# Ids in SBUF and an early residual of tile 0 at the start; another order of squares, additions and stores at the end

**Profiler page.** How to read it: one execution, slowest core, us unless ns; L and a number is a source line. 1 busy time by engine, 2 the same in 40 slices (tenths; PEclk the granted TensorE clock), 3 DMA queues, 4 the chain that set the end, 5 groups by cost and what they waited for, 6 DMA issues and landing times.

```text
span 938.5 us, 15150 instructions
## 1 busy us (share of the span) xinstructions
PE 914.9 (97%) x4884; PEld 789.7 (84%) x4884; DVE 576.1 (61%) x898; ACT 355.9 (38%) x694; POOL 317.9 (34%) x317
## 2 busy tenths in 40 slices
PE   6969999999999999999999999999999999999996
PEld 5858888888888888888888888888888888888885
DVE  4995555656555657555656555656556666556664
ACT  4443432433433443433343333343433343334342
POOL 0023323443323443224443224443224443224432
PEclk9989999999999999999999999999999999999999
DMA  7222112212112222122222122121122221122211
GB/s 258 84 75 89 47 70 92 92 70 92 45 71 92 87 75 86 42 78 92 78 84 78 41 87 92 70 92 69 46 92 92 70 92 65 50 92 92 71 46 67
DMA packets 32600, 75.16 MB, mean 80 GB/s; under 512 B 12745, under 2 KB 13770, under 8 KB 32586
## 3 DMA queue, kind: packets, MB, share of 16 engines
q1 hardware_dynamic: 32138, 74.43, 22.3%
q10 hardware_dynamic: 448, 0.56, 0.2%
HBM read 41.42 MB, written 33.55 MB: 80 GB/s over the span
## 4 chain that ended last, share of the span: by engine, by line
PE 95%; DVE 3%; ACTq 1%; DMA 1%; issue 1%; ACT 0%; DVEq 0%
PE b_ps L845 36%; PE c_ps L845 19%; PE mix_ps L832 12%; PE u_ps L884 9%; PE a_ps L845 9%; PE m_ps L895 9%; DVE w_lo L602 1%; ACTq L241 1%; DMA mixer<-in_L_cond_weights_dram 0%; PE m_ps L832 0%; DMA x_in<-in_x_dram 0%; PE m_ps L845 0%; DVE bias L761 0%; PE mix_ps L895 0%; DVE z L664 0%
## 5 line engine op out<-in xcount | busy, mean ns | idle before, releaser
L418 ACT CAST y_hi<-mix_ps 128x512 fp32r<-128x512 f32 x126 | 74.3, 591 | 315.5 <-PE mix_ps L832 315.5
L359 POOL TENSOR_TENSOR stats<-stats 128x1 f32<-128x1 f32 x32 | 18.7, 586 | 489.5 <-ACT squares L465 489.5
L632 DVE TENSOR_TENSOR s_lo<-s,s_hi 128x512 fp32r<-128x512 f32 x124 | 134.4, 1103 | 4.2
L832 PEld LDWEIGHTS mix_ps<-mixer,x_in 128*128 128x128 f32 x1008 | 123.6, 194 | 15.4 <-issue 10.6
L832 PE MATMUL mix_ps<-mixer,x_in 128*128 128x128 f32 x1008 | 124.4, 277 | 9.3 <-issue 8.2
L611 DVE TENSOR_TENSOR y_lo<-mix_ps,y_hi 128x512 fp32r<-128x512 f32 x126 | 86.5, 687 | 55.2 <-ACT s L424 44.4
L431 ACT CAST s_hi<-s 128x512 fp32r<-128x512 f32 x124 | 76.6, 618 | 114.2 <-POOL s L333 93.4
L345 POOL TENSOR_TENSOR z<-z,x_in 128x512 f32<-128x512 f32 x61 | 79.0, 1295 | 116.8 <-ACT squares L446 116.8
L845 PE MATMUL b_ps<-w_hi,y_hi 128*128 128x512 f32 x256 | 100.1, 391 | 0.0
L845 PE MATMUL b_ps<-w_lo,y_hi 128*128 128x512 f32 x256 | 100.0, 390 | 0.0
L845 PE MATMUL b_ps<-w_hi,y_lo 128*128 128x512 f32 x256 | 99.6, 389 | 0.0
(11 more groups left out here) (120 smaller groups left out, 1843.0 us busy)
## 6 DMA issues: line engine op xcount, KB each, us to landing
x_in<-in_x_dram SPq DMA_DIRECT2D x64, 512.0 KB, 3.6
out_dram<-z SPq DMA_DIRECT2D x63, 512.0 KB, 2.7
w_lo_raw<-in_L_ffn_W_dram SPq DMA_DIRECT2D x8, 256.0 KB, 6.4
mixer<-in_L_cond_weights_dram SPq DMA_DIRECT2D x126, 16.0 KB, 2.1
w_hi_raw<-in_L_ffn_W_dram SPq DMA_DIRECT2D x6, 256.0 KB, 6.2
w_hi_raw<-in_L_ffn_W_dram ACTq DMA_DIRECT2D x2, 256.0 KB, 4.3
a_lo_raw<-in_L_ffn_A_dram SPq DMA_DIRECT2D x1, 512.0 KB, 7.4
b_lo_raw<-in_L_ffn_B_dram SPq DMA_DIRECT2D x1, 512.0 KB, 6.9
```

Source lines behind the costliest of these rows:

```text
L359: nc.gpsimd.tensor_tensor(stat(NORM_Z, 1), stat(Z_SQ, 1), half, ALU.pow).then_inc(norm_z_ready[1], 1)
L418: nc.scalar.copy(y_part(y_hi, r, h), source(h)).then_inc(y_hi_ready, 1)
L632: nc.vector.tensor_tensor(s_lo[:, n, :, :], s_raw(n), s_hi[:, n, :, :].bitcast(fp32), ALU.subtract).then_inc(s_lo_ready, 1)
L832: made = nc.tensor.matmul(source(h)[:, k, :], x_in[:, slot, (h * HC + k) * P:(h * HC + k + 1) * P], mixer[:, r, :], start=True, stop=True)
```

**Starting point.**

| what | value |
|---|---|
| median of 3 runs | 942.87 us |
| profiled execution: its time, its span | 940.29 us, 938.5 us |
| TensorE (PE) busy | 914.9 us, 97% |
| VectorE (DVE), ScalarE (ACT), GpSimd (POOL) busy | 61%, 38%, 34% |
| mean granted clock of TensorE | 0.99 |

**Task.**

```python
def cond(x, weights, condition):             # a 64x64 mixer for each of 128 blocks
    return einsum('bct,bcd->bdt', x, weights[condition])

def ffn(y, W, b, A, B, p_scores):            # y is 128 x 64 x 1024, W 1024 x 1024, E*R = 128
    z = einsum('bsd,od->bso', y, W) + b
    u = einsum('bsd,edr->ebsr', y, A)
    m = einsum('ebsr,ero,e->bso', u, B, p_scores)
    gamma = minimum(0.5 * norm(z, axis=-1) / (norm(m, axis=-1) + 1e-6), 1.0)
    return z + gamma * m

out = x + ffn(cond(x, cond_weights, ids), W, b, A, B, p_scores)
```

**Patch.** At the start the ids are loaded to SBUF first, and the first four mixers take their ids from there instead of from DRAM; ScalarE loads its table before its first mixer; b is scaled by p on ScalarE instead of VectorE; tile 0's square, its residual, and the loads of x tile 4 and its mixer come earlier; the difference of the biases is made earlier. At the end ScalarE squares m of tile 1 ahead of z of tile 1, x is added to z in x's place without waiting for the squares, tile 1 is closed in two halves around the last addition of tile 0, and the last four half stores are issued as they come ready, the last one from ScalarE's queue.

```diff
         def first_condition(engine, t, q):
             n = t * PER + q
-            return engine.value_load(condition.rearrange("(o n) -> o n", o=1)[:, n:n + 1], min_val=0, max_val=E - 1)
+            return engine.value_load(cond_ids[0:1, n:n + 1], min_val=0, max_val=E - 1)
...
+            sp.dma_start(cond_ids[:, :], condition.rearrange("(o n) -> o n", o=1)).then_inc(ids_loaded, 16)
             sp.dma_start(x_in[:, 0, :], x_tiles[0]).then_inc(x_loaded[0], 16)
             sp.wait_ge(mixer_zeroed, 1)
+            sp.wait_ge(ids_loaded, 16)
             sp.dma_start(first_mixer(0, 0), cond_block(first_condition(sp, 0, 0))).then_inc(mixer_loaded[0], 16)
...
             load_w(W12)
-            sp.dma_start(cond_ids[:, :], condition.rearrange("(o n) -> o n", o=1)).then_inc(ids_loaded, 16)
             load_w(W21)
...
+                    if first:
+                        sp.wait_ge(residual0_ready, 2)
+                        sp.dma_start(x_in[:, 0, :], x_tiles[4]).then_inc(x_loaded[0], 16)
+                        sp.wait_ge(mix_done, halves(2, 1))
+                        load_mixer(4, 0)
                     if not closing:
                         sp.wait_ge(residual1_ready, p)
...
-                    if not closing:
+                    if not first and not closing:
                         sp.wait_ge(residual0_ready, 2 * p)
...
-            sp.wait_ge(out1_ready, PAIRS)
-            sp.dma_start(out_tiles[TILES - 1], z1[:, :]).then_inc(out1_stored, 16)
             for h, c in enumerate((lo, up_)):
-                sp.wait_ge(out0_ready, PAIRS + h)
-                sp.dma_start(out_tiles[TILES - 2][:, c], z0[:, 1, c]).then_inc(out0_stored, 16)
+                sp.wait_ge(out1_ready, PAIRS + h)
+                sp.dma_start(out_tiles[TILES - 1][:, c], z1[:, c]).then_inc(out1_stored, 16)
+            sp.wait_ge(out0_ready, PAIRS)
+            sp.dma_start(out_tiles[TILES - 2][:, lo], z0[:, 1, lo]).then_inc(out0_stored, 16)
...
@@ gpsimd, end
+            norm_m(PAIRS - 1, 1)
             norm_z1(PAIRS - 1)
-            norm_m(PAIRS - 1, 1)
...
@@ scalar, start
-            act.wait_ge(mixer_zeroed, 1)
-            act.dma_start(first_mixer(0, 1), cond_block(first_condition(act, 0, 1))).then_inc(mixer_loaded[0], 16)
-            for k in range(2):
-                act.dma_start(raw11[:, k, :], w_blocks[W11][k]).then_inc(w_loaded[W11][k], 16)
-            act.dma_start(first_mixer(1, 1), cond_block(first_condition(act, 1, 1))).then_inc(mixer_loaded[1], 16)
+            act.dma_start(raw11[:, 0, :], w_blocks[W11][0]).then_inc(w_loaded[W11][0], 16)
             act.wait_ge(half_set, 1)
             nc.scalar.activation(table_out, half, ACT.Square).then_inc(table_loaded, 1)
+            act.wait_ge(mixer_zeroed, 1)
+            act.wait_ge(ids_loaded, 16)
+            act.dma_start(first_mixer(0, 1), cond_block(first_condition(act, 0, 1))).then_inc(mixer_loaded[0], 16)
+            act.dma_start(raw11[:, 1, :], w_blocks[W11][1]).then_inc(w_loaded[W11][1], 16)
+            act.dma_start(first_mixer(1, 1), cond_block(first_condition(act, 1, 1))).then_inc(mixer_loaded[1], 16)
...
             split_w(W22)
+            act.wait_ge(bm_loaded, 16)
+            act.wait_ge(p_loaded, 16)
+            nc.scalar.activation(b_raw, b_raw, ACT.Copy, scale=p_col).then_inc(bm_scaled, 1)
...
                 copy_y(1, h, True)
+            square_z12(0, 0, z11_squared)
             split_t(T4, 0)
...
             square_m1(0, True)
-            square_z12(0, 0, m_squared[1])
...
@@ scalar, end (in order: square of m of tile 1, z of tile 1, m of tile 0, z12 of tile 0)
+            nc.scalar.activation(squares[:, :], m_ps[:, :], ACT.Square,
+                                 accum_out=stat(M_SQ, 1)).then_inc(m_squared[1], 1)
...
+            nc.scalar.activation(squares[:, :], z1[:, :], ACT.Square,
+                                 accum_out=stat(Z_SQ, 1)).then_inc(z1_squared, 1)
...
             square_z12(PAIRS - 1, 1, m_squared[0])
+            act.wait_ge(out0_ready, PAIRS + 1)
+            act.dma_start(out_tiles[TILES - 2][:, up_], z0[:, 1, up_]).then_inc(out0_stored, 16)
...
@@ vector, start
-            dve.wait_ge(bm_loaded, 16)
-            dve.wait_ge(p_loaded, 16)
-            nc.vector.tensor_scalar(b_raw, b_raw, p_col, None, ALU.mult).then_inc(bm_scaled, 1)
...
             make_t1(1)
+            nc.vector.tensor_tensor(bias[:, 2, :], bias[:, 0, :], bias[:, 1, :], ALU.subtract
+                                    ).then_inc(bias_difference_ready, 1)
...
             nc.vector.tensor_tensor(z1[:, up_], m_ps[:, lo], bias[:, 1, :], ALU.add).then_inc(z22_ready, 1)
+            dve.wait_ge(z11_squared, 1)
+            dve.wait_ge(z12_squared, 1)
+            nc.vector.tensor_tensor(z0[:, 0, :], z0[:, 0, :], x_in[:, 0, :], ALU.add).then_inc(residual0_ready, 2)
             split_t(T4, 0)
...
             split_t(T1, 1)
-            nc.vector.tensor_tensor(bias[:, 2, :], bias[:, 0, :], bias[:, 1, :], ALU.subtract
-                                    ).then_inc(bias_difference_ready, 1)
...
             add_p4_bias(1)
-            dve.wait_ge(z12_squared, 1)
-            nc.vector.tensor_tensor(z0[:, 0, :], z0[:, 0, :], x_in[:, 0, :], ALU.add).then_inc(residual0_ready, 2)
             split_t(T3, 1)
...
@@ vector, end
-            dve.wait_ge(z1_squared, PAIRS)
-            nc.vector.tensor_tensor(z1[:, :], z1[:, :], x_in[:, 3, :], ALU.add).then_inc(residual1_ready, 1)
-            make_z12(PAIRS - 1, 1)
-            make_gamma(PAIRS - 1, 1)
-            add_m1(PAIRS - 1)
-            dve.wait_ge(z12_squared, PAIRS)
-            nc.vector.tensor_tensor(z0[:, 1, up_], z0[:, 1, up_], x_in[:, 2, up_], ALU.add).then_inc(residual0_ready, 1)
+            nc.vector.tensor_tensor(x_in[:, 3, :], z1[:, :], x_in[:, 3, :], ALU.add).then_inc(residual1_ready, 1)
+            make_gamma(PAIRS - 1, 1)
+            def close_1(c):
+                nc.vector.scalar_tensor_tensor(out=z1[:, c], in0=m_ps[:, c], scalar=stat(GAMMA, 1), in1=x_in[:, 3, c],
+                                               op0=ALU.mult, op1=ALU.add).then_inc(out1_ready, 1)
...
+            close_1(lo)
+            make_z12(PAIRS - 1, 1)
+            close_1(up_)
+            dve.wait_ge(z12_ready, PAIRS)
+            nc.vector.tensor_tensor(x_in[:, 2, up_], z0[:, 1, up_], x_in[:, 2, up_], ALU.add).then_inc(residual0_ready, 1)
             make_gamma(PAIRS - 1, 0)
...
-            for c in (lo, up_):
-                nc.vector.scalar_tensor_tensor(out=z0[:, 1, c], in0=m_last_ps[:, c], scalar=stat(GAMMA, 0),
-                                               in1=z0[:, 1, c], op0=ALU.mult, op1=ALU.add).then_inc(out0_ready, 1)
+            for c, x_sum in ((lo, z0[:, 1, lo]), (up_, x_in[:, 2, up_])):
+                nc.vector.scalar_tensor_tensor(out=z0[:, 1, c], in0=m_last_ps[:, c], scalar=stat(GAMMA, 0), in1=x_sum,
+                                               op0=ALU.mult, op1=ALU.add).then_inc(out0_ready, 1)
```

More of the change, by code:

```diff
@@ L314, in _ @@
             steps(sp, step)
-            sp.wait_ge(out1_ready, PAIRS)
-            sp.dma_start(out_tiles[TILES - 1], z1[:, :]).then_inc(out1_stored, 16)
             for h, c in enumerate((lo, up_)):
-                sp.wait_ge(out0_ready, PAIRS + h)
-                sp.dma_start(out_tiles[TILES - 2][:, c], z0[:, 1, c]).then_inc(out0_stored, 16)
+                sp.wait_ge(out1_ready, PAIRS + h)
+                sp.dma_start(out_tiles[TILES - 1][:, c], z1[:, c]).then_inc(out1_stored, 16)
+            sp.wait_ge(out0_ready, PAIRS)
+            sp.dma_start(out_tiles[TILES - 2][:, lo], z0[:, 1, lo]).then_inc(out0_stored, 16)
             sp.wait_ge(out0_stored, 16 * (PAIRS + 1))
-            sp.wait_ge(out1_stored, 16 * PAIRS)
+            sp.wait_ge(out1_stored, 16 * (PAIRS + 1))
         @block.gpsimd
@@ L444, in square_z11 @@
                     act.wait_ge(z12_squared, p)
+                    act.wait_ge(m_squared[1], p)
                     act.wait_ge(z0_sum_ready, p)
@@ L460, in square_z1 @@
                 if opening:
-                    act.wait_ge(z11_squared, 1)
+                    act.wait_ge(z12_squared, 1)
                 else:
@@ L475, in square_m1, with square_m0 @@
                                      accum_out=stat(M_SQ, 1)).then_inc(m_squared[1], 1)
-            def square_m0(p, first, after_z11=True):
+            def square_m0(p, first):
                 act.wait_ge(m_done[0], p + 1)
[L480 to L483, removed]
+                act.wait_ge(z11_squared, p + 2)
                 if not first:
                     act.wait_ge(norm_m_ready[0], p)
-                nc.scalar.activation(squares[:, :], (m_ps[:, :] if after_z11 else m_last_ps), ACT.Square,
+                nc.scalar.activation(squares[:, :], m_ps[:, :], ACT.Square,
                                      accum_out=stat(M_SQ, 0)).then_inc(m_squared[0], 1)
-            act.wait_ge(mixer_zeroed, 1)
```

(46 more changed lines are left out.)

**Outcome.** The edit saved 1.8% of the run time.

The kernel after takes 925.03 us as the median of 4 runs (924.33 to 925.1), beside 942.56 us (938.2 to 942.97) for the kernel before in the same comparison: 17.5 us less, a ratio of 0.9823 with a 95% interval of 0.9801 to 0.9845.

A forecast was written before the change was run, and what follows sets the result against it. TensorE, busy for 97% of the span, was taken as the bound, with only the first 74 us and last 13 deciding. Opening 3.5 + 8.2 - 1.5 + 1, about 11 us, plus about 1 at the end: 942.9 - 12 = 931 us, range 926 to 936.

The forecast's parts named there:

- The wait of 8.2 us falls to nearly nothing, with 1.5 us lost to VectorE and 1 us won at the clock: TensorE's wait ending at 69.62: x tile 4's transfer gets hidden, gaining 8.2 us, less 1.5, plus about 1.
- only the scaling of b leaves VectorE there: Around the early residual: VectorE, almost full, gains a 1.1 us addition and loses only b's scaling, costing about 1.5 us.
- The ids in SBUF bring the second mixer and the first W products 3.5 us sooner.: At the start: block ids read from SBUF instead of DRAM bring second mixer, weights' queue and first W products 3.5 us earlier.
- about 2 us for the ids' transfer: At the start: one transfer of the ids to SBUF costs about 2 us, set against the shortened id reads.
- the two id reads on ScalarE's queue, put at 2.3 us each: At the start: both DRAM id reads of about 2.3 us shrink to some tenths with the ids in SBUF.
- the low clock behind the long wait: Mixing after TensorE's 8.2 us wait: 3.76 us at a lowered clock, to get about 1 us shorter.
- The end gives 1 us.: After the last product: half of tile 1's addition fits earlier and the second store has its own queue, about 1 us.
- In sum 942.9 less 12, with a range for 4 to 16 us.: Whole kernel: opening about 11 us plus end about 1 us, giving 931 us; range widened because runs spread by 4.8 us.
- the strongest way to a gain of nothing: Opening: VectorE's earlier addition and the ids' transfer cancel the gains, about 944 us; within 0.5% had chance 0.04, slower 0.01.
- VectorE's addition delaying the splits by as much as the transfer gave: First part of the way to 944 us: the earlier addition delays VectorE's splits by all the x transfer gave.
- The ids' transfer costing what the reads did: Second part of the way to 944 us: loading the ids to SBUF costs as much as the DRAM reads did.

**Why the prediction was right in its direction and wrong in its size.**

The main cause of the 17.5 us is the early residual of tile 0. Before, x tile 4 could be loaded only at 65.1 us, when VectorE had added tile 0's x, and TensorE stood for 8.2 us. In the kernel after the addition is done at 40.1 us and that wait is gone. With that addition and the two loads behind it put back alone, the changed kernel took 933.4 us instead of 925.0; with them alone put into the kernel before, it took 932.2 us instead of 940.9. Both say 8 to 9 us, about half of the whole. The other half is the start, up to 5.6 us, the end, under 1 us, and 2.3 us by which the profiled execution of before was shorter than its median.

Point by point:

- **The wait of 8.2 us falls to nearly nothing, with 1.5 us lost to VectorE and 1 us won at the clock** (7.7 us together). Right in mechanism, 1 us too small: the traces give 8.7 us. The loss was 0.8 and 0.5 us of new waits for y_lo (the low parts that VectorE writes), with some 0.5 us more for starting up again. The low clock was worth more than 1 us: 1.8 us on the mixing (3.76 to 1.95) and 0.4 us on the product behind it (3.15 to 2.72). The prediction also said that only the scaling of b leaves VectorE there; the difference of the biases, 1.78 us before, leaves that stretch too.
- **The ids in SBUF bring the second mixer and the first W products 3.5 us sooner.** This is the step that failed: the term was the most mis-sized of the sum and measured 5.6 us in the two profiled executions. The second mixer landed 4.3 us sooner (13.05 to 8.79). The prediction set about 2 us for the ids' transfer, which took 1.24 us; the two id reads on ScalarE's queue, put at 2.3 us each, took 1.87 and 2.33 us before. The other 1.4 us are the second mixing itself, 3.40 us at half clock behind a pause of 4.7 us, and 2.02 us now that the pause is 0.9 us. The prediction saw the low clock behind the long wait and put nothing for it behind the shorter one. With the ids and ScalarE's order at the start put back the kernel took 929.1 us (927.5 to 933.4), 4.0 us more, so in the median of executions the start may be worth less than in the pair of profiles.
- **The end gives 1 us.** Right: 0.9 us in the traces, and with the old end alone 0.5 us in the times and 0.8 us in the trace.
- **In sum 942.9 less 12, with a range for 4 to 16 us.** The range as stated, 926 to 936, is 7 to 17 us less than 942.9, and the measured gain lies beyond either. The sum took terms read from an execution of 940.3 us away from a median of 942.9 us. The spans differ by 15.2 us, the medians by 17.5 us, and the other 2.3 us are how far the profiled execution of before lay below the median of its kind. The misses of 2.1 us at the start, of 1 us at the wait and of these 2.3 us make up nearly all of the 5.5 us between 12 and 17.5.

What these 2.3 us consist of is shown in part. The kernel before with idle matmuls in its two pauses, with the first of the two mixings begun 0.9 us later and the second 0.7 us sooner, took 937.3 us beside 941.1 us. So the clock behind the pauses carries about 3.8 us, of which the two profiled mixings and the product show 1.4, 1.7 and 0.4. In seven executions of the kernel before on one chip, the mean granted clock fell from 0.994 over 0.991 to 0.989 as the time rose from 939.6 over about 940.9 to 941.7 us. On another chip nine of ten executions follow such an order (0.992 at 938.4, 0.991 at 939.8 to 940.5, 0.989 at 941.8 to 942.3 us), and one does not (0.993 at 941.6 us). Part of the scatter can be in the start: the second mixer, issued at 9.3 to 9.6 us, was there between 11.7 and 14.0 us in four kernels with the old start. The kernel after has no long pause in its first 92 us, a mean clock of 0.997 to 0.999 and executions within 0.8 us. That the 2.3 us are just these two things was not isolated.

The single steps do not add up either. Undone one at a time in the kernel after, the early residual, the start and the end cost 8.3, 4.0 and 0.5 us, 12.8 us together, where the two kernels differ by 17.5 us, or by 16 us against the 941 us that the kernel before took beside these runs. Seen from the other side, the kernel before with the early residual alone is still 7.2 us behind the kernel after. About 2 us of that gap stand in the traces: its second mixer let the mixing begin at 13.72 us, in the kernel after with its start undone at 11.80 us. The rest stays open.

What the prediction named as the strongest way to a gain of nothing had two parts. VectorE's addition delaying the splits by as much as the transfer gave did happen to the extent of 1.3 us of waits, no further. The ids' transfer costing what the reads did, did not: it took 1.24 us. Moving the bias difference and the scaling of b is worth at most about 0.6 us by the traces, and no run isolates it.

**What to carry to other kernels.**

A load into a slot of a ring waits for the last reader of the slot, so a cheap last reader (here one addition of 1.2 us) is worth moving far ahead even on a nearly full engine. When a long pause of TensorE is removed, add to it what the same instructions take longer behind it than elsewhere, and look behind every pause, not only the longest. Where single executions scatter by microseconds, put the forecast on the difference from the profiled execution and widen the range by the distance of that execution from the median.

**What the runs showed of the hardware.**

- Filling pauses of 4.7 and 8.2 us with useless matmuls took 3.8 us off a kernel of 941 us: the granted clock stayed at 1.00 and sixteen matmuls took 2.02 us instead of 3.40 and 3.76.
- The low clock falls on whatever comes first behind a long pause. With a pause of 3.6 us ahead of the first mixing, that one took 3.51 us and the second 1.95; with one of 3.0 us ahead of the second, 2.02 and 3.50 us. Behind pauses of 0.9 to 1.8 us the same mixing took 2.02 us.
- A 16 KB transfer issued at 9.3 to 9.4 us on one queue, 0.6 to 0.8 us behind a W chunk of 256 KB on the other, landed 3.7, 4.2 and 4.6 us later in three kernels. One issued at 9.59, 0.45 us ahead of such a chunk, landed 2.1 us later. That the order is the cause was not tested.
- An id read from DRAM held ScalarE's queue for 1.87 us and the second time for 2.33 us in its longest piece. From SBUF that piece is 0.48 us, and 0.28 us the second time, on SyncE's queue in the chain of the kernel after:

```profile
2.03 0.48 SPq L240
...
4.47 0.28 SPq L240
```

- A subtraction of two SBUF operands on VectorE took 1.78 us in three kernels while GpSimd added two SBUF operands, and 0.68 us in the kernel after, while it was idle. The Trainium skill, "SBUF — State Buffer", "SBUF: two separate sides", says that a VectorE instruction with two SBUF inputs contends with a GpSimd instruction that reads SBUF; the traces agree.
